# Turning the router's rows on TensorE instead of through DRAM, with a second probability buffer and another order on GpSimd, in an attention and expert layer

## The chip, the cores and the metric

The kernel runs on one core of one Trainium2 chip. Its engines work side by side, each through its own list of instructions in order: TensorE (PE in the rows; PEld is its weight load), VectorE (DVE), ScalarE (ACT), GpSimd (POOL), and SyncE (SP), which here only issues DMAs. They are tied together by semaphores alone. The metric is the time of one launch in microseconds (us); less is better.

## The reference

The layer takes 4096 tokens of width 512 (`x`) and 3202 context rows, and computes

```
x = x + xattn(ctx, ctx, layernorm(x))          # single-head softmax attention, then Wo
x = x + ffn(layernorm(x))                      # 16 experts, top 2 of a softmax router, capacity 512 each
# router: g = xn @ w_router; top_k(softmax(g), 2); position = running count of tokens of that expert
# expert: silu(xn @ w_gate) * (xn @ w_fc) @ w_proj, weighted by the router's probability
```

Everything is float32 in the reference. The kernel splits each float32 operand of a matrix product into a high and a low float16 part and adds three products (high x high, high x low, low x high).

## The kernel before

**Stages.** `setup` folds the weights and makes the keys `kT` and values `vv` (to about 200 us of the profile). `attend` handles 32 tiles of 128 tokens (about 200 to 1390 us). `experts` gathers the rows of each expert, applies it and scatters the result (the rest). Only `attend` changes.

**One step of `attend`.** Step t overlaps the scores and the softmax of tile t+1, the product with the values of tile t, the layernorm and router logits of tile t-1, and the choice of experts of tile t-2. All engines have the same step loop, each with its own list:

- TensorE: `scores(t+1, c)` for seven chunks of four key tiles (the last has one), then `times_values(t)`: 25 key tiles k of three matmuls each into `acc`. Between them stand small jobs: `row_sum` behind k=0, `greatest(t+1)` behind k=8 (turns the per-query maxima), `spread(t+1)` behind k=10 (puts the maximum on all partitions), `logits(t-1)` behind k=16.
- ScalarE: `copied` moves each chunk of scores to `s_T`; among the copies stand `rows_high(t-1)` (normalizes the rows) and `query_high(t+2)`. Then come `tail_values(t)`, three `exponentials` (key tiles in three groups) and three `high` (their float16 part into `pT`).
- VectorE: `residual(t-1)` (line 1074: `acc` times the inverse sum plus `xb`, and the statistics), `route(t-2)`, the `maximum` of each chunk (line 1026) with `rows_low`, `row_blocks`, `query` and `place` among them, `inverse(t)`, `shift(t+1)` (line 1035 takes the maximum over keys, line 1037 makes a diagonal of it, line 1046 subtracts it), three `low`.
- GpSimd: `deviation(t-1)`, `deviation_q(t+2)`, `scatter(t-2)` (two indirect DMAs), `add_bias(t)` (lines 830 and 834: builds `xb`, the input plus the part of the last two keys), `sums(t+1)` (lines 870 to 875: adds the exponentials up).

**How rows reach the router.** The logits need the normalized rows with the feature on the partition. `row_blocks` turns the 32x32 blocks of `row16` on VectorE, SyncE stores the result (`store_row_blocks`) and loads it back block by block with four DMAs (`load_row_blocks`) into `xrT`; `logits` waits for these on `r_in`. Queries take the same kind of path into `qt` (`turn_query`).

**What sets the order.** No scheduler: each engine's list is the order of the Python calls, and each `wait_ge` holds everything that stands behind it on its engine. `residual(t)` waits for all of `times_values(t)` and for `xb_rdy`, which `add_bias(t)` raises.

Of the kernel before, what the change touches and what calls it, by code (L numbers as in the profile page):

```python
# [21 lines left out]
ALU = mybir.AluOpType  # L22
ACT = mybir.ActivationFunctionType
# [571 lines left out]
def attend(nc, v):  # L595
# [24 lines left out]
    with ExitStack() as c_:  # L620
# [3 lines left out]
        s_T = [buf(f"s_T{b}", [P, NK, P], F32) for b in range(2)]  # L624
        pT = buf("pT", [P, 2, NK, P], F16)
        rm = buf("rm", [P, CH, P], F32)
# [20 lines left out]
        row16 = buf("row16", [P, 2 * D], F16)  # L647
        row_bl = buf("row_bl", [P, 2 * D], F16)
        q_bl = buf("q_bl", [P, 2 * D], F16)
# [38 lines left out]
        ps_x = c_.enter_context(nc.psum_tensor("ps_x", [P, 512], F32))  # L688
        ps_y = c_.enter_context(nc.psum_tensor("ps_y", [P, 512], F32))

        a_const = sem("a_const")
# [8 lines left out]
        sum_rdy, rs_pe = sem("sum_rdy"), sem("rs_pe")  # L700
        rb_rdy, rb_out, r_in = sem("rb_rdy"), sem("rb_out"), sem("r_in")
        qb_rdy, qb_out = sem("qb_rdy"), sem("qb_out")
# [27 lines left out]
        with nc.Block() as block:  # L730
            @block.sync
            def _(sp):
# [20 lines left out]

                def store_row_blocks(t):
                    sp.wait_ge(rb_rdy, t + 1)
                    sp.dma_start(blocks_r, row_bl[:]).then_inc(rb_out, 16)

                def load_row_blocks(t):
                    sp.wait_ge(rb_out, 16 * (t + 1))
                    blocks_in(xrT, blocks_r, r_in)  # L760

                def turn_query(t):
# [12 lines left out]
                def step(t, post, more_x, more_q, turn_q):  # L775
                    if post:
                        store_x1(t - 1)
                        store_rows(t - 1)
                        store_row_blocks(t - 1)
                    if more_q:  # L780
                        load_xq(t + 3)
                    if post:
                        load_row_blocks(t - 1)
                    if turn_q:
                        turn_query(t + 2)
                    if more_x:
                        sp.wait_ge(xb_rdy, t + 1)
                        load_x(t + 1)
# [9 lines left out]
                store_rows(NT - 1)  # L798
                store_row_blocks(NT - 1)
                load_row_blocks(NT - 1)  # L800
                sp.wait_ge(x1_out, 16 * NT)
                sp.wait_ge(r_out, 16 * NT)
                sp.wait_ge(r_in, 16 * NB * NT)
                sp.wait_ge(q_in, 16 * NB * (NT - 2))

            @block.gpsimd
            def _(pool):
# [69 lines left out]
                def step(t, h, post, more, more_q, placed=True):  # L877
                    if post:
                        deviation(t - 1)
                    if more_q:  # L880
                        deviation_q(t + 2)
                    if post and placed:
                        scatter(t - 2)
                    add_bias(t)
                    if more:
                        sums(t + 1, 1 - h)

                sums(0, 0)
# [13 lines left out]
            def _(act):  # L902
# [21 lines left out]
                def high(t, h, g):  # L924

                    a, b = groups[g]
                    act.wait_ge(ex_rdy, NG * t + g + 1)
                    if not isinstance(t, int) or t > 0:
                        act.wait_ge(pv_part, NG * (t - 1) + g + 1)
                    act.activation(pT[:, 0, a:b, :], s_T[h][:, a:b, :], ACT.Copy).then_inc(p_hi, 1)  # L930

                def rows_high(t):
                    act.wait_ge(mv_rdy, t + 1)
                    wait_for(act, rb_rdy, t)
                    act.activation(xs2[:], x1[:], ACT.Identity, bias=neg_mean[:]).then_inc(xs_rdy, 1)
                    act.wait_ge(xs_rdy, t + 1)
                    act.wait_ge(rs_rdy, t + 1)
                    wait_for(act, r_out, 16 * t)
                    act.activation(row16[:, 0:D], xs2[:], ACT.Copy, scale=rstd[:]).then_inc(xs_hi, 1)

                def tail_values(t):
                    act.wait_ge(rinv_rdy, t + 1)
                    wait_for(act, xb_rdy, t)
                    for i in range(TAIL):
                        act.activation(v_rel[:, i, :], v_tail[:, i, :], ACT.Copy, scale=p_rel[:, i:i + 1]).then_inc(vr_rdy, 1)

                def router_sum(t):
# [12 lines left out]
                def step(t, h, post, more, more_q, copies=True, placed=True):  # L960
                    for c in range(NCH if more and copies else 0):
                        copied(t + 1, 1 - h, c)
                        if c == 3 and post and placed:
                            router_sum(t - 2)
                        if c == 2 and post:
                            rows_high(t - 1)
                        if c == 4 and more_q:
                            query_high(t + 2)
                    if post and not more:
                        router_sum(t - 2)  # L970
                        rows_high(t - 1)
                        tail_values(t)
                    if more:
                        tail_values(t)
                        tail_exp(t + 1)
                        exponentials(t + 1, 1 - h, 0)
                        exponentials(t + 1, 1 - h, 1)
                        high(t + 1, 1 - h, 0)
                    if more:
                        exponentials(t + 1, 1 - h, 2)  # L980
                        high(t + 1, 1 - h, 1)
                    if post and not more:
                        router_sum(t - 1)
                    if more:
                        high(t + 1, 1 - h, 2)
# [26 lines left out]
                step(NT - 1, 1, True, False, False)  # L1012
                rows_high(NT - 1)
                router_sum(NT - 1)
                act.wait_ge(rx_done, NT)

            @block.vector
            def _(dve):
# [30 lines left out]
                def low(t, h, g):  # L1049
                    a, b = groups[g]  # L1050
                    dve.wait_ge(p_hi, NG * t + g + 1)
                    dve.tensor_tensor(pT[:, 1, a:b, :], s_T[h][:, a:b, :], pT[:, 0, a:b, :], ALU.subtract).then_inc(p_lo, 1)  # L1052

# [30 lines left out]
                def rows_low(t):  # L1084
                    dve.wait_ge(xs_hi, t + 1)
                    dve.scalar_tensor_tensor(out=row16[:, D:2 * D], in0=xs2[:], scalar=rstd[:], in1=row16[:, 0:D],
                                             op0=ALU.mult, op1=ALU.subtract).then_inc(xs_lo, 1)

                def row_blocks(t):
                    dve.transpose(row_bl[:], row16[:]).then_inc(rb_rdy, 1)  # L1090

# [70 lines left out]
                def step(t, h, post, more, more_q, placed=True):  # L1162
                    if post:
                        residual(t - 1)
                    for c in range(NCH if more else 0):
# [5 lines left out]
                        if c == 2 and post:  # L1171
                                rows_low(t - 1)
                        if c == 3 and post:
                            row_blocks(t - 1)
                        if more_q:
                            query(t + 2, c)
                    if not more:
                        route(t - 2)
                        place(t - 2)
                        rows_low(t - 1)  # L1180
                        dve.drain()
                        row_blocks(t - 1)
                    inverse(t)
# [31 lines left out]
                rows_low(NT - 1)  # L1215
                dve.drain()
                row_blocks(NT - 1)
                route(NT - 1)
# [6 lines left out]
            def _(pe):  # L1225
# [39 lines left out]

                def times_values(t, post, more):
                    wait_for(pe, x1_rdy, t)
                    ends = [b - 1 for a, b in groups]
                    for k in range(NK):
                        for g, (a, b) in enumerate(groups):  # L1270
                            if k == a:
                                pe.wait_ge(p_lo, NG * t + g + 1)
                        last = three_passes(pe, acc[:], (pT[:, 0, k, :], pT[:, 1, k, :]),
                                            (vv[:, k, 0, :], vv[:, k, 1, :]), k == 0, k == NK - 1)
# [6 lines left out]
                        if more and k == 10:  # L1281
                            spread(t + 1)
                        if post and k == 16:
                            logits(t - 1)
# [3 lines left out]
                def logits(t):  # L1288

                    pe.wait_ge(r_in, 16 * NB * (t + 1))  # L1290
                    wait_for(pe, idx_rdy, t)
# [14 lines left out]

                def step(t, post, more, placed=True):
                    for c in range(NCH if more else 0):
# [5 lines left out]
                    else:  # L1314
                        places(t - 2)
                    times_values(t, post, more)

# [12 lines left out]
                pe.wait_ge(wr_lo, 1)  # L1330
                times_values(0, False, True)
                step(1, True, True, False)
                with pe.Fori(2, NT - 2) as t:
                    step(t, True, True)
                step(NT - 2, True, True)
                step(NT - 1, True, False)
                logits(NT - 1)
# [518 lines left out]
```

## Time and profile before

| | |
|---|---|
| median of 3 runs | 1750.41 us (1749.34 to 1751.77) |
| profiled execution | 1751.77 us, of which the span of the profile is 1750.0 us |
| busy: PE / DVE / POOL / ACT | 1595.0 / 1214.7 / 861.5 / 693.1 us |
| `attend`, steady steps | about 240 to 1340 us |

A busy time is the union of an engine's instructions. Each row of a timeline is one instruction (or several like ones, xN), with its start and its length in us, and in brackets how long its engine stood idle before it and what ended that. The steady part repeats every 36 us, so one step is read in detail, and its start is fixed by line 1035, which runs once in a step.

### The profile page before, as it was taken

The numbers are of one execution on the slowest core, as the hardware profiler recorded it, in microseconds if no ns is written. First come the engines' busy times: TensorE is split into PE (matmuls) and PEld (weight loads), VectorE is DVE, ScalarE is ACT, GpSimd is POOL, SyncE is SP. The second block draws the span as 40 slices with busy tenths as digits, with TensorE's granted clock in tenths as the row PEclk, the third lists the DMA queues.
The fourth block names the chain that finished last, engine by engine and source line by source line (L and its number), as shares of the span: only waits on it lengthen the run. The fifth ranks groups of instructions, "written<-read, shape, count | busy, mean of one in ns | idle before, by whom it ended". The sixth has DMA issues, their size and how long they took to land. (4 is left out here: it accounts for less than half of the span.)

```text
span 1750.0 us, 41197 instructions
## 1 busy us (share of the span) xinstructions
PE 1595.0 (91%) x15565; PEld 1047.8 (60%) x15565; DVE 1214.7 (69%) x2303; ACT 693.1 (40%) x1028; POOL 861.5 (49%) x832
## 2 busy tenths in 40 slices
PE   8999989999999999999999999999997289999974
PEld 4444768667776677766776667766674144545430
DVE  4343276888878888788887888878886365555524
ACT  2433244334443444434443343443443134545440
POOL 0100064566555665566655666556666246565540
PEclk9999999999999999999999999999998689999985
DMA  4310112322223322323223232232322159899869
GB/s 156 92 45 10 50 32 62 60 57 58 54 62 59 60 55 54 68 52 66 54 54 66 55 60 54 60 60 54 60 49 48 38 183 207 220 205 220 190 93 378
DMA packets 339923, 155.75 MB, mean 89 GB/s; under 512 B 268642, under 2 KB 285026, under 8 KB 339876
## 3 DMA queue, kind: packets, MB, share of 16 engines
q1 hardware_dynamic: 317424, 111.05, 25.8%
q0 software_dynamic: 16896, 35.42, 10.5%
q10 hardware_dynamic: 5556, 8.66, 1.3%
q8 instruction: 29, 0.48, 0.1%
q14 instruction: 18, 0.15, 0.0%
HBM read 95.04 MB, written 60.06 MB: 89 GB/s over the span
## 5 line engine op out<-in xcount | busy, mean ns | idle before, releaser
L45 PE MATMUL sc<-qt,kT 128*128 128x128 f16 x3100 | 523.6, 219 | 3.4 <-POOL before L824 3.4
L46 PE MATMUL sc<-qt,kT 128*128 128x128 f16 x3100 | 523.6, 219 | 0.0
L47 PE MATMUL sc<-qt,kT 128*128 128x128 f16 x3100 | 523.6, 219 | 0.0
L45 PE MATMUL acc<-vv,pT 128*128 128x512 f16 x800 | 304.7, 381 | 4.4 <-DVE pT L1052 4.4
L45 PEld LDWEIGHTS sc<-qt,kT 128*128 128x128 f16 x3100 | 303.7, 98 | 7.4 <-POOL before L824 3.9
L46 PEld LDWEIGHTS sc<-qt,kT 128*128 128x128 f16 x3100 | 303.8, 98 | 3.5
L46 PE MATMUL acc<-vv,pT 128*128 128x512 f16 x800 | 304.9, 381 | 0.0
L47 PE MATMUL acc<-vv,pT 128*128 128x512 f16 x800 | 304.8, 381 | 0.0
L47 PEld LDWEIGHTS sc<-qt,kT 128*128 128x128 f16 x3100 | 303.8, 98 | 0.0
L870 POOL TENSOR_TENSOR sum<-sum,s_T 128x512 f32<-128x512 f32 (+1 forms) x160 | 281.7, 1761 | 26.3 <-ACT s_T L921 5.9
L910 ACT ACTIVATE s_T<-sc 128x512 f32<-128x512 f32 (+1 forms) x224 | 119.7, 548 | 261.9 <-PE sc L47 261.6
L1052 DVE TENSOR_TENSOR pT<-s_T,pT 128x1024 f16<-128x1024 f32 (+1 forms) x96 | 212.3, 2234 | 7.8 <-ACT pT L930 6.3
L1046 DVE TENSOR_TENSOR s_T<-s_T,m_b 128x1024 f32<-128x1024 f32 (+1 forms) x96 | 179.2, 1920 | 2.9
L1026 DVE TENSOR_TENSOR rm<-rm,s_T 128x512 f32<-128x512 f32 (+1 forms) x160 | 99.9, 624 | 103.8 <-ACT s_T L910 84.6
L921 ACT ACTIVATE s_T<-s_T,e_bias 128x1024 f32<-128x1024 f32 (+1 forms) x96 | 113.7, 1184 | 112.1 <-DVE s_T L1046 112.1
L1496 POOL DMA_INDIRECT y_dram<-o_sb,sidx x64 | 102.8, 1606 | 98.5 <-ACT o_sb L1539 82.2
L47 PEld LDWEIGHTS acc<-vv,pT 128*128 128x128 f16 x800 | 78.5, 98 | 95.8 <-issue 2.2
L45 PEld LDWEIGHTS acc<-vv,pT 128*128 128x128 f16 x800 | 82.8, 104 | 81.3 <-issue 5.8
L46 PEld LDWEIGHTS acc<-vv,pT 128*128 128x128 f16 x800 | 78.2, 98 | 77.4 <-issue 1.4
L834 POOL TENSOR_TENSOR xb<-xb,v_rel 128x512 f32<-128x512 f32 x64 | 105.9, 1655 | 28.7 <-issue 18.2
L858 POOL TENSOR_TENSOR rstd_q<-var_q,nhalf 128x1 f32<-128x1 f32 x30 | 16.4, 548 | 199.3 <-DVE var_q L1156 199.3
L930 ACT ACTIVATE pT<-s_T 128x1024 f16<-128x1024 f32 (+1 forms) x96 | 103.8, 1082 | 12.5 <-PE acc L47 12.5
(294 smaller groups left out, 2832.9 us busy)
## 6 DMA issues: line engine op xcount, KB each, us to landing
xq<-in_x_dram SPq DMA_DIRECT2D x32, 256.0 KB, 2.9
x_in<-in_x_dram SPq DMA_DIRECT2D x32, 256.0 KB, 2.9
raw_g<-in_L_ffn_w_gate_dram SPq DMA_DIRECT2D x16, 512.0 KB
raw_f<-in_L_ffn_w_fc_dram SPq DMA_DIRECT2D x16, 512.0 KB
raw_p<-in_L_ffn_w_proj_dram SPq DMA_DIRECT2D x16, 512.0 KB
y_dram<-x SPq DMA_DIRECT2D x32, 256.0 KB, 2.0
rows_dram<-row SPq DMA_DIRECT2D x32, 256.0 KB
blocks_r<-row_bl SPq DMA_DIRECT2D x32, 256.0 KB
```

The source lines that it names most:

```text
L45: pe.matmul(out, s_hi, m_hi, start=first, stop=False)
L46: pe.matmul(out, s_hi, m_lo, start=False, stop=False)
L47: return pe.matmul(out, s_lo, m_hi, start=False, stop=last)
L834: added = pool.tensor_tensor(xb[:], xb[:], v_rel[:, i, :], ALU.add)
L870: pool.tensor_tensor(sum4[:, 0:b - a, :], before_it, s_T[h][:, a:b, :], ALU.add)
L910: act.activation(s_T[h][:, a:b, :].rearrange("p k c -> p (k c)"), sc[c % 3][:, 0:(b - a) * P], ACT.Copy).then_inc(sc_cp, 1)
L921: act.activation(s_T[h][:, a:b, :], s_T[h][:, a:b, :], ACT.Exp, bias=e_bias[:], scale=SM / (XN_S * CTX_S)).then_inc(ex_rdy, 1)
L930: act.activation(pT[:, 0, a:b, :], s_T[h][:, a:b, :], ACT.Copy).then_inc(p_hi, 1)
L1026: dve.tensor_tensor(rm[:, 0:b - a, :], so_far, s_T[h][:, a:b, :], ALU.max)
L1046: dve.tensor_tensor(s_T[h][:, a:b, :], s_T[h][:, a:b, :], m_b[:].unsqueeze(1).to_broadcast([P, b - a, P]), ALU.subtract).then_inc(sub_rdy, 1)
L1052: dve.tensor_tensor(pT[:, 1, a:b, :], s_T[h][:, a:b, :], pT[:, 0, a:b, :], ALU.subtract).then_inc(p_lo, 1)
L1496: pool.indirect_dma_start(y_dram, bass.IndirectOffsetOnAxis(ap=sidx[:, e, j:j + 1], axis=0), o_sb[:, e % 2, j, :], None, bounds_check=Y_LA ...
```

## The change

Four edits, all in `attend`:

1. The rows are turned by eight TensorE transposes (`rows_T`, behind k=2 of `times_values`) into a new PSUM tile `turn`, and ScalarE copies them to `xrT` (`rows_turned`). The block turn on VectorE and the five DMAs of each step are gone.
2. `rows_turned(t-1)` stands on ScalarE behind the first `high` of step t, ahead of the third exponential.
3. `pT` has two buffers, and `high` waits for the values' product of two tiles earlier instead of one. TensorE's loop is written out for two steps for that.
4. On GpSimd `add_bias(t)` stands behind `sums(t+1)` instead of ahead of it.

```diff
-        pT = buf("pT", [P, 2, NK, P], F16)
+        pT = [buf(f"pT{b}", [P, 2, NK, P], F16) for b in range(2)]
+        turn = c_.enter_context(nc.psum_tensor("turn", [P, 2 * KT, P], F16))
@@ SyncE
                     if post:
                         store_x1(t - 1)
                         store_rows(t - 1)
-                        store_row_blocks(t - 1)
                     if more_q:
                         load_xq(t + 3)
-                    if post:
-                        load_row_blocks(t - 1)
@@ GpSimd, step
                     if post and placed:
                         scatter(t - 2)
-                    add_bias(t)
                     if more:
                         sums(t + 1, 1 - h)
+                    add_bias(t)
@@ ScalarE
-                    if not isinstance(t, int) or t > 0:
-                        act.wait_ge(pv_part, NG * (t - 1) + g + 1)
-                    act.activation(pT[:, 0, a:b, :], s_T[h][:, a:b, :], ACT.Copy).then_inc(p_hi, 1)
+                    if not isinstance(t, int) or t > 1:
+                        act.wait_ge(pv_part, NG * (t - 2) + g + 1)
+                    act.activation(pT[h][:, 0, a:b, :], s_T[h][:, a:b, :], ACT.Copy).then_inc(p_hi, 1)
...
+                def rows_turned(t):
+                    act.wait_ge(r_pe, t + 1)
+                    wait_for(act, lg_pe, t)
+                    act.activation(xrT[:], turn[:], ACT.Copy).then_inc(r_in, 1)
...
                         high(t + 1, 1 - h, 0)
+                    if post:
+                        rows_turned(t - 1)
                     if more:
                         exponentials(t + 1, 1 - h, 2)
@@ VectorE, step
-                        if c == 3 and post:
-                            row_blocks(t - 1)
@@ TensorE
+                def rows_T(t):
+                    pe.wait_ge(xs_lo, t + 1)
+                    wait_for(pe, r_in, t)
+                    for k in range(2 * KT):
+                        last = pe.transpose(turn[:, k, :], row16[:, k * P:(k + 1) * P], ident16[:])
+                    last.then_inc(r_pe, 1)
...
+                        if post and k == (2 if more else 8):
+                            rows_T(t - 1)
                         if post and k == 16:
                             logits(t - 1)
...
                 def logits(t):
-                    pe.wait_ge(r_in, 16 * NB * (t + 1))
+                    pe.wait_ge(r_in, t + 1)
...
-                with pe.Fori(2, NT - 2) as t:
-                    step(t, True, True)
+                with pe.Fori(1, NT // 2 - 1) as m:
+                    for h in range(2):
+                        step(2 * m + h, h, True, True)
```

GpSimd before the change, in a steady step, from the scatter on (`xb` is what the residual adds, `sum` the sums of the exponentials of the next tile, `rstdb` the deviation that opens the next step):

```order
L852 DMA tbl_dram<-tok,idx 16384x8 x2
L830 TENSOR_TENSOR xb<-x_in,bo_row 128x512
L834 TENSOR_TENSOR xb<-xb,v_rel 128x512
L834 TENSOR_TENSOR xb<-xb,v_rel 128x512
L870 TENSOR_TENSOR sum<-s_T 128x512
L870 TENSOR_TENSOR sum<-sum,s_T 128x512 x2
L870 TENSOR_TENSOR sum<-sum,s_T 128x128
L872 TENSOR_TENSOR sum<-sum 128x256
L875 TENSOR_TENSOR sum<-sum 128x128
L839 TENSOR_TENSOR rstdb<-var_eb,nhalf 128x1
```

And after it, the same stretch:

```order
L838 DMA tbl_dram<-tok,idx 16384x8 x2
L856 TENSOR_TENSOR sum<-s_T 128x512
L856 TENSOR_TENSOR sum<-sum,s_T 128x512 x2
L856 TENSOR_TENSOR sum<-sum,s_T 128x128
L858 TENSOR_TENSOR sum<-sum 128x256
L861 TENSOR_TENSOR sum<-sum 128x128
L816 TENSOR_TENSOR xb<-x_in,bo_row 128x512
L820 TENSOR_TENSOR xb<-xb,v_rel 128x512
L820 TENSOR_TENSOR xb<-xb,v_rel 128x512
L825 TENSOR_TENSOR rstdb<-var_eb,nhalf 128x1
```

The three instructions that make `xb` moved from ahead of the sums to behind them, so `xb` is there only when the sums of the next tile are done.

ScalarE after the change, in a steady step, from the small exponential of the last two keys on (lines 907 are the exponentials, 916 the high parts):

```order
L902 ACTIVATE p_tail<-s_tail,e_bias 128x2
L907 ACTIVATE s_T<-s_T,e_bias 128x1024
L916 ACTIVATE pT<-s_T 128x1024
L936 ACTIVATE xrT<-turn 128x1024
L907 ACTIVATE s_T<-s_T,e_bias 128x1152
L916 ACTIVATE pT<-s_T 128x1152
```

The copy of the turned rows (line 936) is new; it stands behind two exponentials and a high part, and TensorE's logits wait for it.

## Rows read from the trace of the kernel before

**Rows 1.** Windows of 241 to 1326 us: window, length, busy by engine, PEclk, DMA.
```profile
241.00:1326.00 1085.00, 1035.83 (x12068) 755.74 (x12067) 891.28 (x1752) 453.05 (x687) 631.96 (x620) 1.00 0.28 58
```
**Rows 2.** Waits between 300 and 1337 us: total, times, longest.
```profile
PE ps_y L1259 <- DVE diag L1037: 29.0, 29, 1.3
```
**Rows 3.** Timeline of TensorE, one steady step: start, length, what, [idle before].
```profile
710.98 0.33 PE L1253 MATMUL ps_x<-ident,rm 128*128 128x128 f32 x1 [0.57 <-DVE rm L1033]
...
713.61 0.49 PE L1259 MATMUL ps_y<-diag,ones_f 128*128 128x128 f32 x2 [1.00 <-DVE diag L1037]
...
717.82 0.25 PE L1293 MATMUL ps_m<-w_r,xrT 128*128 128x32 f16 x4
```
**Rows 4.** Timeline of VectorE, line 1035 at the ends of 28 steps.
```profile
312.77 0.29 DVE L1035 TENSOR_REDUCE mx<-ps_x 128x1 f32<-128x130 f32 x1 [0.42 <-PE ps_x L1253]
...
1325.78 0.29 DVE L1035 TENSOR_REDUCE mx<-ps_x 128x1 f32<-128x130 f32 x1 [1.61 <-PE ps_x L1253]
```
**Rows 5.** Timeline of VectorE, one steady step and the start of the next.
```profile
705.35 0.69 DVE L1026 TENSOR_TENSOR rm<-rm,s_T 128x512 f32<-128x512 f32 x1 [2.46 <-ACT s_T L910]
...
711.34 0.29 DVE L1035 TENSOR_REDUCE mx<-ps_x 128x1 f32<-128x130 f32 x1 [0.42 <-PE ps_x L1253]
711.71 1.84 DVE L1037 TENSOR_SCALAR diag<-ident,mx 128x128 f32<-128x128 f32 x1
...
720.81 6.86 DVE L1052 TENSOR_TENSOR pT<-s_T,pT 128x1024 f16<-128x1024 f32 x3
727.59 0.74 DVE L1074 SCALAR_TENSOR_TENSOR x<-acc,rinv,xb 128x512 f32<-128x512 f32 x1
...
736.09 1.24 DVE L1090 STREAM_TRANSPOSE row_bl<-row 128x1024 f16<-128x1024 f16 x1
...
741.70 0.69 DVE L1026 TENSOR_TENSOR rm<-rm,s_T 128x512 f32<-128x512 f32 x1 [2.46 <-ACT s_T L910]
```
**Rows 6.** Timeline of GpSimd, the same step.
```profile
712.17 1.28 POOL L830 TENSOR_TENSOR xb<-x_in,bo_row 128x512 f32<-128x512 f32 x1
...
717.58 2.08 POOL L870 TENSOR_TENSOR sum<-s_T 128x512 f32<-128x512 f32 x1
...
730.86 0.57 POOL L839 TENSOR_TENSOR rstdb<-var_eb,nhalf 128x1 f32<-128x1 f32 x1
```
**Rows 7.** Timeline of VectorE, the first two steps, which have no scatter.
```profile
244.76 0.29 DVE L1035 TENSOR_REDUCE mx<-ps_x 128x1 f32<-128x130 f32 x1 [0.42 <-PE ps_x L1253]
245.13 0.51 DVE L1037 TENSOR_SCALAR diag<-ident,mx 128x128 f32<-128x128 f32 x1
...
278.46 0.29 DVE L1035 TENSOR_REDUCE mx<-ps_x 128x1 f32<-128x130 f32 x1 [1.91 <-PE ps_x L1253]
```
**Rows 8.** Timeline of GpSimd, the first step.
```profile
249.68 2.27 POOL L870 TENSOR_TENSOR sum<-s_T 128x512 f32<-128x512 f32 x1 [2.34 <-ACT s_T L921]
...
262.45 0.56 POOL L839 TENSOR_TENSOR rstdb<-var_eb,nhalf 128x1 f32<-128x1 f32 x1
```
**Rows 9.** Timeline of GpSimd, the last step, where no sums run.
```profile
1352.90 1.27 POOL L830 TENSOR_TENSOR xb<-x_in,bo_row 128x512 f32<-128x512 f32 x1
1354.49 2.67 POOL L834 TENSOR_TENSOR xb<-xb,v_rel 128x512 f32<-128x512 f32 x2 [0.32 <-issue]
```
**Rows 10.** Timeline of ScalarE, the second step, the first high part.
```profile
284.25 1.04 ACT L930 ACTIVATE pT<-s_T 128x1024 f16<-128x1024 f32 x1
```
**Rows 11.** The page's groups: line, engine, names, shape, count, busy and mean ns, idle.
```profile
L1532 ACT ACTIVATE xTe<-tp 128x1024 f16<-128x1024 f16 x32 | 32.6, 1019 | 48.5 <-PE tp L1760 36.6 <-issue 11.9
```
**Rows 12.** Chain of waits, in the experts: transposes of float16 rows.
```profile
1438.07 0.89 PE tp L1760 x16
```
**Rows 13.** Timeline of TensorE behind the last step.
```profile
1380.90 0.29 PE L1293 MATMUL ps_m<-w_r,xrT 128*128 128x32 f16 x4 [15.89 <-DMA xrT<-blocks_r]
```
**Rows 14.** Windows at the start of the steps, columns as in rows 1.
```profile
230.00:234.00 4.00, 0.00 (x0) 0.00 (x0) 3.76 (x6) 0.84 (x2) 3.71 (x3) 1.00 0.00 0
234.00:238.00 4.00, 3.20 (x9) 1.23 (x10) 0.92 (x2) 0.61 (x1) 3.43 (x7) 0.52 0.03 6
```

More of the change, by code:

```diff
@@ L647, in attend @@
         row16 = buf("row16", [P, 2 * D], F16)
-        row_bl = buf("row_bl", [P, 2 * D], F16)
         q_bl = buf("q_bl", [P, 2 * D], F16)
@@ L700, in attend @@
         sum_rdy, rs_pe = sem("sum_rdy"), sem("rs_pe")
-        rb_rdy, rb_out, r_in = sem("rb_rdy"), sem("rb_out"), sem("r_in")
+        r_pe, r_in = sem("r_pe"), sem("r_in")
         qb_rdy, qb_out = sem("qb_rdy"), sem("qb_out")
@@ L752, in blocks_in @@
                                      blocks.rearrange("(g d) (k i c) -> i d k g c", d=BL, i=NB, c=BL)[i]).then_inc(done, 16)
[L754 to L760, printed above, removed]
                 def turn_query(t):
@@ L798, in _ @@
                 store_rows(NT - 1)
-                store_row_blocks(NT - 1)
-                load_row_blocks(NT - 1)
                 sp.wait_ge(x1_out, 16 * NT)
                 sp.wait_ge(r_out, 16 * NT)
-                sp.wait_ge(r_in, 16 * NB * NT)
                 sp.wait_ge(q_in, 16 * NB * (NT - 2))
@@ L927, in high @@
                     act.wait_ge(ex_rdy, NG * t + g + 1)
-                    if not isinstance(t, int) or t > 0:
-                        act.wait_ge(pv_part, NG * (t - 1) + g + 1)
-                    act.activation(pT[:, 0, a:b, :], s_T[h][:, a:b, :], ACT.Copy).then_inc(p_hi, 1)
+                    if not isinstance(t, int) or t > 1:
+                        act.wait_ge(pv_part, NG * (t - 2) + g + 1)
+                    act.activation(pT[h][:, 0, a:b, :], s_T[h][:, a:b, :], ACT.Copy).then_inc(p_hi, 1)
                 def rows_high(t):
                     act.wait_ge(mv_rdy, t + 1)
-                    wait_for(act, rb_rdy, t)
+                    wait_for(act, r_pe, t)
                     act.activation(xs2[:], x1[:], ACT.Identity, bias=neg_mean[:]).then_inc(xs_rdy, 1)
@@ L1013, in _ @@
                 rows_high(NT - 1)
+                rows_turned(NT - 1)
                 router_sum(NT - 1)
@@ L1051, in low @@
                     dve.wait_ge(p_hi, NG * t + g + 1)
-                    dve.tensor_tensor(pT[:, 1, a:b, :], s_T[h][:, a:b, :], pT[:, 0, a:b, :], ALU.subtract).then_inc(p_lo, 1)
+                    dve.tensor_tensor(pT[h][:, 1, a:b, :], s_T[h][:, a:b, :], pT[h][:, 0, a:b, :], ALU.subtract).then_inc(p_lo, 1)
                 def inverse(t):
@@ L1087, in rows_low @@
                                              op0=ALU.mult, op1=ALU.subtract).then_inc(xs_lo, 1)
-                def row_blocks(t):
-                    dve.transpose(row_bl[:], row16[:]).then_inc(rb_rdy, 1)
                 def query_blocks(t):
@@ L1180, in step @@
                         rows_low(t - 1)
-                        dve.drain()
-                        row_blocks(t - 1)
                     inverse(t)
@@ L1215, in _ @@
                 rows_low(NT - 1)
-                dve.drain()
-                row_blocks(NT - 1)
                 route(NT - 1)
@@ L1264, in row_sum, with times_values @@
                     pe.matmul(ps_y[:, P:P + 1], sum1[:], ones_f[:, 0:1], start=True, stop=True).then_inc(rs_pe, 1)
-                def times_values(t, post, more):
+                def rows_T(t):
[4 more added lines that the diff above has]
+                    last.then_inc(r_pe, 1)
+                def times_values(t, h, post, more):
                     wait_for(pe, x1_rdy, t)
@@ L1272, in times_values @@
                                 pe.wait_ge(p_lo, NG * t + g + 1)
-                        last = three_passes(pe, acc[:], (pT[:, 0, k, :], pT[:, 1, k, :]),
+                        last = three_passes(pe, acc[:], (pT[h][:, 0, k, :], pT[h][:, 1, k, :]),
                                             (vv[:, k, 0, :], vv[:, k, 1, :]), k == 0, k == NK - 1)
@@ L1305, in places, with step @@
                               start=False, stop=True).then_inc(pos_pe, 1)
-                def step(t, post, more, placed=True):
+                def step(t, h, post, more, placed=True):
                     for c in range(NCH if more else 0):
@@ L1315, in step @@
                         places(t - 2)
-                    times_values(t, post, more)
+                    times_values(t, h, post, more)
                 pe.wait_ge(a_const, 13)
@@ L1330, in _ @@
                 pe.wait_ge(wr_lo, 1)
-                times_values(0, False, True)
-                step(1, True, True, False)
-                with pe.Fori(2, NT - 2) as t:
-                    step(t, True, True)
-                step(NT - 2, True, True)
-                step(NT - 1, True, False)
+                times_values(0, 0, False, True)
+                step(1, 1, True, True, False)
+                with pe.Fori(1, NT // 2 - 1) as m:
+                    for h in range(2):
+                        step(2 * m + h, h, True, True)
+                step(NT - 2, 0, True, True)
+                step(NT - 1, 1, True, False)
+                rows_T(NT - 1)
                 logits(NT - 1)
```

## The prediction

> **What bounds the kernel now.** I read the windows first: between 241 and 1326 us TensorE is busy for 1035.8 of 1085 us at the full clock [rows 1]. That looks like a kernel bound by TensorE, so the waits come next. TensorE waits 29 times for the diagonal that VectorE makes [rows 2]. In the timeline of one step it waits twice: 0.57 us for the maxima and 1.00 us for the diagonal [rows 3]. It is therefore not quite the bound; something that ends in VectorE's line 1035 is. The reader should see in VectorE's rows that line 1035 returns every (1325.78 - 312.77) / 28 = 36.18 us [rows 4], that VectorE works from 711.34 past the low parts at 720.81 and the residual at 727.59 to 736 us without a gap worth the name, and that its one long gap, 2.46 us, ends with ScalarE's copy of the sixth chunk [rows 5]. That copy stands behind `query_high`, which goes back to VectorE over GpSimd. So the loop is: maxima, diagonal, subtraction, low parts, residual, routing, maxima. TensorE without waits would need less. The first step pair shows it: 278.46 - 244.76 = 33.70 us, with VectorE waiting 1.91 us for TensorE [rows 7]. That step has no logits and no places, ten small matmuls; at the 0.89 / 16 = 0.056 us of a transpose [rows 12] they would be 0.56 us at most, and being narrower I take 0.26. TensorE's own loop is then about 33.96 us.
>
> All times below are counted from line 1035 of the same step, called M.
>
> **Eight transposes on TensorE.** Sixteen like ones took 0.89 us [rows 12], so eight add 0.45 us to TensorE's loop: 34.4 us. Bounds: 0, while TensorE waits anyway, and 0.45.
>
> **The block turn and the DMAs go.** 1.24 us of VectorE's busy time leave the loop [rows 5], 1.16 us from start to start, since the next instruction overlaps its end. They lie ahead of the statistics of the query, on which the sixth copy hangs, so all of 1.16 us counts. The DMAs were hidden except behind the last tile, where TensorE waited 15.89 us for them [rows 13].
>
> **The diagonal.** It takes 1.84 us in the steady step and 0.51 us in the first one, where GpSimd has no scatter and no `xb` to make [rows 5, 7]. In the steady step it ends about when GpSimd's line 830 ends, 712.17 + 1.28 = 713.45 us [rows 6]. With `xb` moved away only the end of the scatter, which lasts to 712.17, can hold it: until 0.83 us behind M instead of 2.11, so between 0 and 0.45 us over the free case. I take 0.45. The Trainium skill (SBUF — State Buffer, "SBUF: two separate sides") says that VectorE and GpSimd lock one pair of ports for a whole instruction and the loser is fully blocked; the trace agrees in the 1.84 us. By that rule the hold behind the scatter is a full one, without it it is 0, and over 28 steps the two differ by 13 us.
>
> **The second `pT`.** It frees ScalarE's high parts from TensorE. They end long before the values need them, so it is worth 0 in either direction here.
>
> **The logits.** Today they run 6.48 us behind M [rows 3], 5.5 without the 1.00 us wait. `rows_turned` stands behind the first high part, which in a step without contention starts 284.25 - 278.46 = 5.79 us behind M and takes 1.04 [rows 10, 7]. The copy is new; the nearest row, ScalarE taking 128x1024 float16 from PSUM, is 1.02 us [rows 11]. So `xrT` is there at 7.85 us, or 8.3 with the hold on the diagonal. TensorE then stands 2.4 to 2.8 us at k=16 and its loop becomes 34.4 + 2.4 to 2.8 = 36.8 to 37.2 us. By itself this already uses up what the edits above win.
>
> **`xb` behind the sums.** This is the term that decides. `residual` on VectorE waits for `xb_rdy`. Before, `xb` was done at 717.58 at the latest, 10 us ahead of the residual at 727.59 [rows 6, 5]. Now the chain from M is:
>
> - M to the first sum, with a short diagonal: 249.68 - 244.76 = 4.92 us [rows 8, 7], plus 0.45 for the hold = 5.37 (4.92 to 5.4).
> - the sums with VectorE's subtraction and low parts beside them: 262.45 - 249.68 = 12.77 us [rows 8]; in the steady step 730.86 - 717.58 = 13.28 [rows 6]. I take 12.8, since VectorE will stand idle at their end.
> - `xb` with nothing beside it: 1354.49 + 2.67 - 1352.90 = 4.26 us [rows 9], and some 0.1 to signal.
> - residual to the sixth `maximum`: 741.70 - 727.59 = 14.11 us [rows 5]. This step's three parts, 16.25 + 14.11 + 5.99 = 36.35, lie 0.17 over the mean, as a loop's branch falls in every second step; I take 13.94. Less the block turn: 12.8.
> - sixth `maximum` to the next M: 711.34 - 705.35 = 5.99 us [rows 5].
>
> Sum: 5.37 + 12.8 + 4.36 + 12.8 + 5.99 = 41.3 us, against 36.18. Low end 4.92 + 12.77 + 4.26 + 12.8 + 5.99 = 40.7; high end with 13.28 for the sums and some 0.1 us more for each of two handovers 42.0. Before, the residual started 727.59 - 711.34 = 16.25 us behind M because VectorE itself was busy until then; now VectorE is through with the low parts earlier, at some 15 us, and waits for `xb` until about 22.5. TensorE's 37 us are then covered: it stands 2.6 us at the logits and about 4 us more at the maxima. Behind the waiting residual stand the row statistics, the routing, all maxima and so the next M; ScalarE's `rows_high` and with it the copies behind it wait too, and TensorE has the slack for that.
>
> **The whole.** The step from 244.76 has no routing and no placing, so it grows by 0 to 7.6 us; most of VectorE's second half is missing there, and I take +2.5. The step from 278.46 is a full one: 41.3 instead of 312.77 - 278.46 = 34.31, +7.0. Of the 28 behind it 27 take 41.3; the last has no query work and falls to TensorE's pace, about 37.5: 27 x 41.3 + 37.5 - 1013.0 = +139.6. Behind it the residual of tile 30 comes 22.5 instead of 16.25 us behind M: +6.3, and +0.4 for transposes. Behind the last tile TensorE's wait of 15.89 us shrinks [rows 13]. The residual, its statistics and the two parts of the rows stay in it; block turn, store and load give way to eight transposes at the lower clock (0.9), a copy (1.02) and handovers. Bounds 0 and 15.89 - 1.9 = 14; with about half of the wait being the part that stays, I take -6. Total 2.5 + 7.0 + 139.6 + 6.3 + 0.4 - 6 = +149.8 us. On the profiled execution's 1751.77 that is 1901.6 (its span is 1750.0, and what lies around it stays); the median of the runs lies 1.4 lower, so 1900.
>
> **Rivals.**
>
> 1. *The residual doesn't become late, only the logits bind.* It needs `xb` within 16 us of M, and sums of about 6 instead of 12.8 us. Against it: both rows of the sums. Then TensorE's loop sets the step, 37.2: 28 x (37.2 - 36.18) = +29, first two steps +3.5 and +2.9, tail -6: about 1781 us.
> 2. *Faster: TensorE's own loop.* If `xrT` also came before k=16 and both of TensorE's present waits went, 34.4 us would be the step: 28 x (34.4 - 36.18) = -50, the tail -6: about 1696 us. For it: those are the waits of rows 3, and edits to the diagonal and the block turn do shorten them. Against it: it needs `xrT` at 5.5 us behind M where its copy starts at 6.8, and `xb` too.
> 3. *The clock falls.* TensorE stood idle from 230 to 234 us and the clock was 0.52 in the 4 us behind [rows 14], that is the lower level, 1.2 GHz, for most of it, and it was low for some 7 us in all. The new stand of about 4 us at the maxima is near that. Once per step, 7 us at half speed cost 3.5 and stay within the slack (37.2 + 3.5 = 40.7 < 41.3). Twice per step make 44.2: 28 x (44.2 - 41.3) = +81 more, about 1982 us. The second stand is only 2.6 us, and no row shows a fall behind so short a one. The Trainium skill (TensorE: Matmul & The Clock Gate, Part 1) says that idleness throttles and activity releases; by it some falls behind the longer stand are likely, which the sum carries at no cost.
>
> **How the numbers follow.** Chances: forecast 0.83, rival 1 0.06, rival 2 0.05, rival 3 0.06. The chain's ends 40.7 and 42.0 alone make 27 x -0.6 and 27 x +0.7: 1885 to 1920. The order of contention on GpSimd is new, and one more us in a step is 28 us in all, so I widen to 1860 to 1940. This leaves out the rivals and little of the forecast. What a measurement of this kernel tells from no change is about 0.2%, 3.5 us: faster 0.05, same 0.01, slower 0.94.
>
> **What would show it.** In the new profile: VectorE's maximum over keys every 41.3 us; a wait of VectorE's residual for GpSimd's `xb` of some 7 us in each step, which the old waits don't have; a diagonal well under 1 us; TensorE waiting some 2.6 us at the logits for ScalarE and some 4 us for the maxima; the sums starting about 5.4 us behind M and lasting 12.8. Wrong would be: a residual that starts at once behind the low parts (then rival 1), logits without a wait (then rival 2), or a granted clock well under 1 for much of the steps (rival 3).

## The result and the profile after

The changed kernel takes 1888.71 us (1885.57 to 1892.12, 4 runs) against 1751.09 us for the kernel before in the same comparison; the ratio is 1.0787, with a 95% interval of 1.0764 to 1.081. It is slower by 138 us. Forecast were 1900 us and 1860 to 1940.

The page of the changed kernel, parts 1 and 2:

```profile
span 1888.2 us, 41578 instructions
...
PE 1652.8 (88%) x15821; PEld 1074.0 (57%) x15821; DVE 1038.8 (55%) x2271; ACT 718.9 (38%) x1060; POOL 807.5 (43%) x832
...
PEclk9999999999999999999999999999999859999995
```

VectorE is busy for 176 us less than before and the kernel is 138 us longer: busy time says nothing of a chain. TensorE shows 58 us more busy time, of which the 256 transposes are some 14; most of the rest is that some of its matmuls now run at the lower clock. The digits of PEclk hide this, since 9 stands for anything from 0.9 up; a window has to be asked for. The waits do show where the time went. The changed kernel, 300 to 1450 us (total, times, longest):

```profile
DVE x L1068 <- POOL xb L820: 214.3, 28, 7.7
...
PE ps_x L1238 <- DVE rm L1027: 60.2, 28, 3.0
PE ps_m L1287 <- ACT xrT L936: 58.5, 28, 2.3
```

The residual (now line 1068) waits some 7.7 us for `xb` in each step; this wait did not exist. TensorE waits for the copy of the turned rows (line 936), up to 2.3 us, and for the maxima, up to 3.0 us; in [rows 3] it waits 0.57 us for the maxima and not at all at the logits. VectorE's timeline, from one maximum over keys to the next:

```profile
728.36 0.29 DVE L1029 TENSOR_REDUCE mx<-ps_x 128x1 f32<-128x130 f32 x1 [0.57 <-PE ps_x L1238]
728.73 0.35 DVE L1031 TENSOR_SCALAR diag<-ident,mx 128x128 f32<-128x128 f32 x1
...
731.27 0.29 DVE L1037 COPY m_b<-ps_y 128x128 f32<-128x128 f32 x1 [0.97 <-PE ps_y L1244]
731.65 3.63 DVE L1040 TENSOR_TENSOR s_T<-s_T,m_b 128x1024 f32<-128x1024 f32 x3
...
751.12 0.75 DVE L1068 SCALAR_TENSOR_TENSOR x<-acc,rinv,xb 128x512 f32<-128x512 f32 x1 [7.67 <-POOL xb L820]
...
763.79 0.69 DVE L1020 TENSOR_TENSOR rm<-rm,s_T 128x512 f32<-128x512 f32 x1 [2.45 <-ACT s_T L896]
...
769.78 0.29 DVE L1029 TENSOR_REDUCE mx<-ps_x 128x1 f32<-128x130 f32 x1 [0.42 <-PE ps_x L1238]
```

and GpSimd's in the same step:

```profile
734.15 2.25 POOL L856 TENSOR_TENSOR sum<-s_T 128x512 f32<-128x512 f32 x1 [5.12 <-ACT s_T L907]
...
746.60 1.27 POOL L816 TENSOR_TENSOR xb<-x_in,bo_row 128x512 f32<-128x512 f32 x1
...
749.57 1.28 POOL L820 TENSOR_TENSOR xb<-xb,v_rel 128x512 f32<-128x512 f32 x1 [0.21 <-issue]
```

The diagonal is short (0.35 us here and 0.50 in other steps, where [rows 5] has 1.84) and the three subtractions take 3.63 us. GpSimd starts the sums earlier than before, counted from M (5.8 us, 4.7 in most steps, 6.24 in [rows 5, 6]). But `xb` now ends at 750.85, 22.5 us behind M, and the residual starts 22.8 behind instead of 16.25. All that stands behind it slips by as much.

### The profile page after: what moved, and what is told of

It reads as the page before. It is cut to its first block and busy times, and to the rows that moved or that the text cites. A ratio compares the mean times of both kernels' runs of the same rounds, so it can differ in the third digit from the quotient of the medians.

```text
span 1888.2 us, 41578 instructions
## 1 busy us (share of the span) xinstructions
PE 1652.8 (88%) x15821; PEld 1074.0 (57%) x15821; DVE 1038.8 (55%) x2271; ACT 718.9 (38%) x1060; POOL 807.5 (43%) x832
## 5 line engine op out<-in xcount | busy, mean ns | idle before, releaser
L45 PE MATMUL acc<-vv,pT 128*128 128x512 f16 x800 | 321.2, 401 | 4.3 <-DVE pT L1046 4.3
L46 PE MATMUL acc<-vv,pT 128*128 128x512 f16 x800 | 320.4, 400 | 0.0
L47 PE MATMUL acc<-vv,pT 128*128 128x512 f16 x800 | 319.8, 400 | 0.0
L856 POOL TENSOR_TENSOR sum<-sum,s_T 128x512 f32<-128x512 f32 (+1 forms) x160 | 248.6, 1554 | 31.9 <-issue 17.4
L1046 DVE TENSOR_TENSOR pT<-s_T,pT 128x1024 f16<-128x1024 f32 (+1 forms) x96 | 178.0, 1879 | 79.0 <-ACT pT L916 79.0
L1068 DVE SCALAR_TENSOR_TENSOR x<-acc,rinv,xb 128x512 f32<-128x512 f32 x32 | 24.0, 751 | 237.9 <-POOL xb L820 223.1
L856 POOL TENSOR_TENSOR sum<-s_T 128x512 f32<-128x512 f32 x32 | 72.3, 2260 | 178.7 <-ACT s_T L907 178.7
L47 PEld LDWEIGHTS acc<-vv,pT 128*128 128x128 f16 x800 | 81.9, 102 | 106.0 <-issue 20.7
L45 PEld LDWEIGHTS acc<-vv,pT 128*128 128x128 f16 x800 | 86.2, 108 | 85.2 <-issue 19.6
L46 PEld LDWEIGHTS acc<-vv,pT 128*128 128x128 f16 x800 | 81.6, 102 | 82.1 <-issue 14.6
L1040 DVE TENSOR_TENSOR s_T<-s_T,m_b 128x1024 f32<-128x1024 f32 (+1 forms) x96 | 116.2, 1265 | 2.9
```

Source lines behind the costliest of these rows:

```text
L45: pe.matmul(out, s_hi, m_hi, start=first, stop=False)
L46: pe.matmul(out, s_hi, m_lo, start=False, stop=False)
L47: return pe.matmul(out, s_lo, m_hi, start=False, stop=last)
L856: pool.tensor_tensor(sum4[:, 0:b - a, :], before_it, s_T[h][:, a:b, :], ALU.add)
L1040: dve.tensor_tensor(s_T[h][:, a:b, :], s_T[h][:, a:b, :], m_b[:].unsqueeze(1).to_broadcast([P, b - a, P]), ALU.subtract).then_inc(sub_rdy, 1)
L1046: dve.tensor_tensor(pT[h][:, 1, a:b, :], s_T[h][:, a:b, :], pT[h][:, 0, a:b, :], ALU.subtract).then_inc(p_lo, 1)
```

## The experiments

Twelve kernels, each compared with the kernel before on its own chip. The clock is TensorE's mean granted clock between 300 and 1300 us. Steps are the times from one M to the next, M being line 1035 or its like.

| kernel | us | ratio (95%) | steps, us | clock |
|---|---|---|---|---|
| before | 1751 to 1753 | 1 | 36.0 / 36.4 | 1.00 |
| changed | 1888.7 | 1.079 (1.076 to 1.081) | 40.3 to 40.7, 11 of 41.4 to 41.7 | 0.96 |
| e1 before, `xb` behind the sums | 1949.1 | 1.112 (1.109 to 1.114) | 42.6 to 43.2 | 0.94 |
| e2 changed, `xb` ahead | 1876.0 | 1.068 (1.063 to 1.072) | 38.8 to 41.7 | 0.95 |
| e3 changed, copy early | 1892.0 | 1.079 (1.077 to 1.081) | 40.7 / 41.2 | 0.98 |
| e4 changed, `xb` ahead, behind the diagonal | 1861.3 | 1.063 (1.058 to 1.067) | 38.0 to 40.8 | 0.95 |
| e5 e4 and copy early | 1719.0 | 0.981 (0.980 to 0.983) | 34.4 / 35.5 to 37.0 | 1.00 |
| e6 e5 with one `pT` | 1721.5 | 0.983 (0.981 to 0.985) | 34.4 / 35.7 to 36.8 | 1.00 |
| e7 changed, spread at k=9 | 1876.2 | 1.071 (1.069 to 1.072) | 40.3 to 40.6 | 0.97 |
| e8 changed, `xb` ahead, copy early | 1743.1 | 0.995 (0.993 to 0.997) | 35.0 / 36.5 to 37.8 | 1.00 |
| e9 e6 with TensorE's loop of one step | 1698.2 | 0.969 (0.968 to 0.970) | 34.4 | 1.00 |
| e10 before, TensorE's loop of two steps | 1758.0 | 1.003 (1.002 to 1.004) | 36.0 / 36.4, five of 36.7 to 37.0 | 1.00 |
| e11 before, `xb` behind the diagonal | 1732.0 | 0.988 (0.986 to 0.989) | 35.4 | 1.00 |
| e12 e9 without that wait | 1721.9 | 0.982 (0.980 to 0.983) | 35.2 / 35.4 | 1.00 |

**e1: the move of `xb` by itself.** The kernel before with this alone:

```diff
-                    add_bias(t)
                     if more:
                         sums(t + 1, 1 - h)
+                    add_bias(t)
```

> The kernel before with one edit: GpSimd makes xb behind the sums. Theory A (the residual waits for xb): the step is the changed kernel's 40.45 us between two maxima plus the 1.16 us of the block turn that is still there, 41.6 us; about 1915 to 1925 us, slower than the changed kernel, with a wait of the residual for xb of some 6 us. Rival B (the logits' copy on ScalarE is what costs): near the kernel before, 1751 us or a little under, since this kernel has no such copy.

Measured 1949 us, +196: this edit alone makes the kernel slower than all four together. The residual waits, in e1 between 300 and 1400 us:

```profile
DVE x L1074 <- POOL xb L834: 182.1, 26, 7.7
```

Rival B fell. The excess over the expected 1915 to 1925 is the clock: TensorE, which stands for up to 4.8 us at the maxima, runs at 0.94, VectorE waits 0.7 to 1.05 us in each full step for the product that spreads the maxima, and the steps last 42.6 to 43.2 us instead of 41.6. e7 tries this term by itself.

**e2: `xb` back ahead of the sums, all else as changed** (the diff of e1 the other way round).

> The changed kernel with xb made ahead of the sums again. Theory A with the logits as the next bound: the diagonal takes 1.84 us again, so the first high part starts 8.3 us behind the maximum, xrT is there at 10.35 us and TensorE, at k=16 at 6.5 us, stands 3.9 us; step 39.5 us, total about 1840 us. Rival B' (the copy of the turned rows is hidden, VectorE's loop is the bound): VectorE's loop less the block turn, 35.0 us, total about 1713 us.

1876 us: taking away the deciding term wins only 13 of 138 us. The rival with 1713 is out, and the forecast that the logits come next held in kind: TensorE waits up to 3.7 us for `xrT`. In size it was 36 us short, and the clock is at 0.95; e4 shows what that costs.

**e3: the copy of the turned rows early.**

```diff
+                        if post:
+                            rows_turned(t - 1)
                         tail_values(t)
                         tail_exp(t + 1)
...
-                    if post:
+                    if post and not more:
                         rows_turned(t - 1)
```

> The changed kernel with the copy of the turned rows moved ahead of the last two keys' values on ScalarE, where it idles 4.6 us. Theory A: the stand of 2.3 us at the logits goes, but it was covered, and the stand at the maxima grows by as much; the time stays at 1889 us within 5 us, up or down with how often the clock falls behind the longer stand. Rival B: the copy costs 2.3 us in each of 28 steps, so the time falls by some 64 us to 1825.

1892 us, no change: in the changed kernel the stand at the logits is covered. So e2 and e3, each alone, win 13 and nothing, and each of the two faults hides the other; e8 takes away both and wins 146.

**e4: `xb` ahead of the sums, but behind the diagonal.** The new wait is for `s_tail`, which VectorE makes right behind the diagonal:

```diff
+                    if more:
+                        pool.wait_ge(st_rdy, t + 2)
+                    add_bias(t)
                     if more:
                         sums(t + 1, 1 - h)
-                    add_bias(t)
```

> The changed kernel with xb ahead of the sums, and GpSimd waiting for the small scores of the last two keys (made right behind the diagonal) before it starts xb. Theory A with the logits next: the diagonal stays short (0.5 us), the residual no longer waits, and TensorE's loop with its stand of 2.3 us at the logits is the step, 36.9 us; total about 1772 us, clock at 1.00. Rival B'': the stand at the logits is absorbed, the step is 34.4 us and the total about 1697 us. Rival C (the diagonal is held by the two indirect DMAs as well): the diagonal takes 1 us or more.

1861 us instead of 1772. The diagonal takes 0.29 us, so rival C is out; the stand at the logits is 3.4 us, so is rival B''. TensorE in e4:

```profile
759.24 0.27 PE L1289 MATMUL ps_m<-w_r,xrT 128*128 128x32 f16 x4 [3.38 <-ACT xrT L938]
...
760.10 0.39 PE L45 MATMUL acc<-vv,pT 128*128 128x512 f16 x1
...
761.13 0.64 PE L45 MATMUL acc<-vv,pT 128*128 128x512 f16 x1
...
762.41 0.63 PE L45 MATMUL acc<-vv,pT 128*128 128x512 f16 x1
```

and VectorE's three subtractions in the same step, which took 3.63 us in the changed kernel:

```profile
752.70 5.79 DVE L1042 TENSOR_TENSOR s_T<-s_T,m_b 128x1024 f32<-128x1024 f32 x3
```

Two things were missing in the estimate. The copy ends at 8.7 us behind M instead of 7.6, because `xb` is made beside the subtraction and slows it; so the stand is 3.4 us and not 2.3, some 31 us over 28 steps. And less than 2 us behind the stand the matmuls of line 45, every third one, start 1.28 us apart instead of 0.65, the lower of the two clock levels. Between 300 and 1290 us 23 of 25 stands are followed by this within 4 us, so most stands at the logits are paid more than once: the steps last 38.0 to 40.8 us, and some 60 of the 90 us over the estimate are left for the clock.

**e5: e4 and e3 together.**

> The kernel of e4 (xb ahead of the sums, started behind the diagonal) with the copy of the turned rows moved early on ScalarE as in e3. Theory A with the clock: e4 lay at 1861 and not at 1772 because each stand of 3.4 us at the logits is followed by a fall of the clock, which lengthens TensorE's loop by 1.7 us and more. Without the stand TensorE has no wait over 1 us, the clock stays at 1.00, and the step is TensorE's own loop, 34.4 to 34.6 us: about 1700 us. Rival D (something else in TensorE's list has become slower, the loop written out for two steps or the 8 transposes): the step stays over 36 us and the total over 1750 us.

1719 us: 142 less than e4, 173 less than e3. The clock is back at 1.00, no wait of TensorE lies over 2 us, and half of the steps last the 34.40 us of its own loop. The other half last 35.5 to 37.0, so rival D holds in part: something in TensorE's list has become slower, though the total is far below 1750. The waits of e5, 300 to 1300 us, name no engine for it:

```profile
PE sc L47 <- issue: 12.5, 13, 1.4
...
PE sc L45 <- DMA qt<-blocks_q: 5.3, 8, 1.1
```

**e6: one buffer for the probabilities** (e5 with `pT` and its wait as before the change).

> The kernel of e5 with one buffer for the probabilities, as before the change. Theory A: the high parts have slack, the second buffer is worth nothing, same time as e5 within 3 us. Rival E: the last high part waits for the values' product, the low part and the residual behind it slip, and with a step of 34.4 us this shows as 1 us per step, 28 us.

1721.5 us; the intervals of e5 and e6 overlap. The second buffer is worth nothing that can be measured here, and rival E is out.

**e7: the spread earlier in TensorE's list** (changed kernel, `k == 10` to `k == 9`).

> The changed kernel with the product that spreads the maxima behind k=9 instead of k=10. In the changed kernel's trace 11 of 28 steps last 41.5 to 41.7 us instead of 40.4, and in them the subtraction starts 1.1 us later. Theory F: those are the steps in which the clock falls just at the maxima, so that the six matmuls up to the spread take 2.6 instead of 1.3 us; with three of them only, the spread comes in time at either level, all steps last 40.4 us, and the total falls by some 12 us to about 1877. Rival G: those steps are longer for another reason (the loop, GpSimd), and the time stays at 1889.

1876.2 us, and the 27 full steps last 40.3 to 40.6 us. Theory F held, in the steps and in the total, though the clock falls here as before: the falls no longer reach the chain. TensorE in the changed kernel, in a long step:

```profile
727.84 0.48 PE L1238 MATMUL ps_x<-ident,rm 128*128 128x128 f32 x1 [2.53 <-DVE rm L1027]
728.11 0.63 PE L45 MATMUL acc<-vv,pT 128*128 128x512 f16 x1
...
730.67 0.56 PE L1244 MATMUL ps_y<-diag,ones_f 128*128 128x128 f32 x2
```

The six matmuls between the two take 2.56 us, and VectorE waits 0.97 us for the spread, which it doesn't in the short steps.

**e8: `xb` ahead without a wait, copy early.**

> The changed kernel with xb ahead of the sums without any wait (as before the change) and the copy of the turned rows early. Theory A: neither the residual nor the logits wait, so what is left is VectorE's loop less the block turn, with the diagonal slow again: 36.18 - 1.16 = 35.0 us a step, about 1713 us. Rival H: TensorE's waits for maxima and diagonal still make it fall in clock, and the total is at 1751 or more.

1743 us, 30 over theory A, with the clock at 1.00, so rival H is wrong in its cause. Every second step lasts the 35.0 us forecast, and the others 36.5 to 37.8.

**e9: TensorE's loop one step long** (on e6).

```diff
-                with pe.Fori(1, NT // 2 - 1) as m:
-                    for h in range(2):
-                        step(2 * m + h, h, True, True)
+                with pe.Fori(2, NT - 2) as t:
+                    step(t, True, True)
```

> The kernel of e6 (xb ahead and behind the diagonal, early copy, one buffer for the probabilities) with TensorE's loop one step long again, as before the change. In e5 steps of 34.40 and of 36.4 to 36.7 us alternate, the waits name issue 13 times for up to 1.6 us on TensorE, and the queue of instructions moved 149 packets instead of 29. Theory I: a loop of two steps no longer stays where TensorE takes its instructions from and is fetched again in each round, 2.2 us for each two steps; with one step all last 34.4 us and the total falls by 14 x 2.2 = 31 us to about 1690. Rival K: the alternation comes from the loops of two steps on the other engines, and the time stays at 1720.

1698.2 us, 0.969 of the kernel before (0.968 to 0.970): the best of the study. The last 28 steps all last 34.40 or 34.41 us, and the queue of instructions is down again. Its line on the page of the changed kernel:

```profile
q8 instruction: 149, 2.44, 0.5%
```

and of e9, as of the kernel before:

```profile
q8 instruction: 29, 0.48, 0.1%
```

So the 120 packets more belong to the loop of two steps, and with them some 23 us, and e5's waits for the DMA of `qt` were not the cause. Rival K is out. The Trainium skill (Runtime: NRT & Kernel Launch, "Instruction fetch mechanics") says that a taken branch whose target is not in the part already fetched has to wait for a DMA of it; these lines agree.

**e10: the long loop in the kernel before.**

> The kernel before with one edit: TensorE's loop written out for two steps. Theory I: 149 instead of 29 packets on the queue of instructions, a stall of 2.2 us for each two steps; TensorE has 0.6 to 0.7 us of slack at the maxima, so 1.5 us of it show every second step, 14 x 1.5 = 21 us: about 1773 us. Rival K: no difference, 1751 us.

1758 us, +0.31% (0.21% to 0.41%): the direction of theory I, at a quarter of its size. The queue moved 95 packets, 66 and not 120 more. The trace has them in seven of the 14 rounds only, nine in each; this is the stretch from 638 to 711 us, and the next one, to 784 us, has none:

```profile
q8 instruction: 9, 0.15, 0.8%
```

In five of these seven rounds a step lasts 36.7 to 37.0 us instead of 36.4, and TensorE's waits name issue there, at up to 1.2 us. In the other two the steps are no longer than before.

**e11: the wait of e4 in the kernel before.**

> The kernel before with one edit: GpSimd waits for the small scores behind the diagonal before it starts xb. Theory A: the diagonal falls from 1.84 to 0.3 to 0.5 us, VectorE's loop from 36.18 to 34.8 us, which is the step, since TensorE's own is 33.96: about 1713 us. Rival L: the blocks of the turned rows come back from DRAM too late for k=16 or the subtraction is slowed by xb beside it, so the time stays over 1740.

1732 us, two fifths of the way to the best kernel with one wait. The diagonal takes 0.5 us or less, and the residual starts 14.7 us behind M instead of 16.25. The step is 35.4 us instead of 34.8, and rival L's causes are not it: the logits do not wait, and the subtraction takes no longer than before. Some 0.55 us are lost again in the routing behind the residual, where VectorE's lines 1106 and 1119 (1104 and 1117 before) take 0.55 and 0.47 us instead of 0.24 and 0.18; counted from M they now fall beside the last sums on GpSimd. That this is the reason is how the trace reads, and was not tried.

**e12: e9 without that wait.**

> The kernel of e9 without GpSimd's wait: rows turned on TensorE, early copy, xb ahead of the sums, one buffer, TensorE's loop one step long. Theory A: VectorE's loop less the block turn is the step, 35.0 us, the diagonal is slow; about 1715 us, against 1743 of e8, whose only other differences are the second buffer and the two-step loop. Rival M: 1743 as e8, then the two-step loop did not cost e8 anything.

1722 us, 21 less than e8: the long loop again, since the second buffer is worth nothing (e6). Against e9 the short diagonal (0.29 to 0.50 us instead of 1.35 to 1.55) is worth 24 us.

## Why the prediction was right, and where it was not

**The deciding step held.** Because `xb` is made behind the sums, the residual waits 7.7 us in each step (forecast: some 7), and the loop runs over GpSimd. Its terms:

| term | forecast | measured |
|---|---|---|
| M to first sum | 5.37 | 4.70; 5.8 in 11 steps |
| sums | 12.8 | 12.45 |
| `xb` and handover | 4.36 | 4.25 + 0.27 |
| residual to sixth maximum | 12.8 | 12.67 and 12.85 |
| sixth maximum to M | 5.99 | 5.99 |
| step | 41.3 | 40.5 or 41.6 in the mean, over 28 steps 40.81 |

Over the 28 steps from 318.91 to 1461.53 us the growth is 1142.6 - 1013.0 = 129.6 us (forecast 139.6). The two steps ahead of them grew by 1.3 and 6.3 us (2.5 and 7.0), what lies behind by 2.5 (0.7), and the M ahead of them came 1.5 us earlier, which was not forecast; among the kernels of this study it differs by up to 4.6 us. Of the 2.5 us behind, 2.3 lie behind the last logits, where the change touches nothing. Behind the last tile TensorE stands 7.57 and 1.12 us with 1.03 us of transposes between, 9.7 us where [rows 13] has 15.89: the 6 us less came as forecast.

**The hold on the diagonal was not there.** The step took 0.45 us for the scatter's DMAs. In the trace the last one runs from 728.05 to 729.03, the diagonal starts at 728.73 within it, and the next VectorE instruction starts 0.20 us later. Without the hold the sums start 4.70 us behind M. Before, the DMAs lay in the same place, so the 1.84 us came from `xb`'s instructions; e4 and e11, in which these wait until the diagonal is made, have 0.29 to 0.51 us. The prediction weighed a full hold behind the scatter against none; there was none. That VectorE's instruction, begun first by the trace, was then held by line 830 behind it is how the trace reads; the cause in the chip was not tried.

**The clock was put at no cost, and that was wrong in two places.** The prediction held that no row shows a fall behind a stand of 2.6 us, and that falls stay in TensorE's slack. In the changed kernel matmuls run at the lower level behind stands of 2.30 and 2.53 us, among others. In 11 steps this happens between maximum and spread, which is on the chain and not in the slack: 11 x 1.1 = 12 us, shown by e7. The slower matmuls also fill part of the time that TensorE was to stand: at the maxima it stands 1.4 to 3.0 us where 4 were forecast, at the logits 1.4 to 2.3 where 2.6 were.

**So the total owes something to luck.** M to the first sum was 0.67 us too long in each step and the sums 0.35, together some 28 us over 27 steps; the handover of `xb` was 0.16 too short, 4 us, and the clock left out was 12 us. What remains is about the 10 us between 139.6 and 129.6.

**The rivals' prices.** Rival 1, only the logits bind, was priced at 1781 us; e4 is this case and takes 1861. The stand of 2.4 to 2.8 us was 3.4, and nearly each was followed by the slow clock. So the step that the prediction had wrong in kind is the clock at no cost: without the term called deciding, most of the 138 us would have stayed (e2). Rival 2, TensorE's own loop, was priced at 34.4 us and 1696 us; e9 is this case, with 34.40 us and 1698. The 0.45 us of the transposes can be read by themselves: the step from 244.76, where TensorE is the bound, grew from 33.70 to 34.15 us in e9. That leaves the 33.96 us of the loop.

**The second `pT`** was put at 0 and is 0 (e6), but the loop of two steps that came with it was not seen as an edit of its own. It costs 21 to 23 us where TensorE is, or nearly is, the bound (e6 to e9, e8 to e12). In the changed kernel TensorE stands at the maxima anyway, and the long steps follow the clock and not every second step; that the loop costs nothing there was not tried by itself.

What stays open is why the long loop is fetched in only half of the rounds in e10, and what in the chip makes VectorE's small instructions longer in e11.

## What to carry to other kernels

When an instruction is moved behind a long one on its engine, add up the whole chain from the loop's fixed point to whoever waits for it; 10 us of slack were there, and the move took 16. The short diagonal that the reorder brings is had without it by a wait in the right place: one wait, some 21 us (e11). When two faults hide each other, undo them together as well as one at a time: e2 and e3 alone show 13 and 0 us, both together 146 (e8), and with the short diagonal kept 170 (e5).

## What the runs showed of the hardware

- Stands of TensorE of 1.9 to 3.0 us between dense matmuls were followed by a stretch at the lower clock level (matmuls 0.43 us apart instead of 0.215) 22 times in the changed kernel between 300 and 1290 us, others of up to 2.5 us were not. Stands of up to 1.3 us in the kernel before, 1.5 in e11 and 1.6 in e6 never were: the clock stayed at 1.00, in the kernel before for 1085 us [rows 1]. The Trainium skill (TensorE: Matmul & The Clock Gate, "HAM oscillation — how this bites in real kernels") has the same pattern, a wait of some 3 to 5 us in each round and each next round beginning cold; in e4 3.4 us did it 23 times in 25, for some 60 us, and in the changed kernel shorter stands did.
- A loop of TensorE of two steps (some 1640 matmuls and weight loads) was fetched again in each round and one of a single step (820) was not: 149 against 29 packets, and 1.1 to 2.8 us a round where TensorE was the bound or near it (e5, e6, e8). One of 1608 was fetched in 7 of 14 rounds (e10).
- The diagonal, 128x128 float32 with one tensor input, took 1.84 us with `xb` starting 0.46 us behind it and 0.29 to 0.51 us with GpSimd waiting (e4, e11). Two indirect DMAs of GpSimd over the same time did not hold it (0.35 us).
- VectorE's three subtractions of float32, with two tensor inputs, took 3.63 us alone and 5.79 us beside GpSimd's `xb` (e4).
